# GpSimd waits for each group of indirect transfers to land before it issues the next

**Profiler page.** One profiled execution on the slowest core, in us unless ns is written; L12 is line 12 of the kernel. 1 busy time (PEld: TensorE's weight loads), 2 busy tenths in 40 slices (PEclk: granted clock), 3 DMA queues, 4 the chain that ended last, 5 costly groups with the idle time before them and its releaser, 6 DMA issues. The chain is left out here.

```text
span 7037.4 us, 85722 instructions
## 1 busy us (share of the span) xinstructions
PE 4223.8 (60%) x18026; PEld 2746.4 (39%) x18027; DVE 3143.4 (45%) x8308; ACT 857.9 (12%) x2517; POOL 3236.2 (46%) x3301
## 2 busy tenths in 40 slices
PE   6921111167899677777775658888888743333333
PEld 6800000022499534344434544444444433333322
DVE  6911111167697455555556771121211244444445
ACT  2200000011210011111110001010010012222221
POOL 0077777700000256666651005646646446666663
PEclk9965555588899787877777989998898855555555
DMA  4300000023477466666663537676676543323332
GB/s 122 88 17 2 2 2 11 2 56 93 145 258 262 149 181 173 181 174 183 174 186 86 145 115 253 215 241 212 209 244 210 180 120 72 72 70 74 74 70 57
DMA packets 564874, 910.99 MB, mean 129 GB/s; under 512 B 100563, under 2 KB 402664, under 8 KB 526004
## 3 DMA queue, kind: packets, MB, share of 16 engines
q1 hardware_dynamic: 459630, 742.44, 32.8%
q0 software_dynamic: 105024, 166.00, 10.4%
HBM read 677.34 MB, written 230.78 MB: 129 GB/s over the span
## 5 line engine op out<-in xcount | busy, mean ns | idle before, releaser
L2039 POOL DMA_INDIRECT l_edges_by_src<-l_by_src,src_i x816 | 790.7, 969 | 1474.7 <-POOLq L1773 984.1
L3029 POOL DMA_INDIRECT l_gathered<-l_table,l_st x816 | 778.3, 954 | 1007.4 <-issue 837.0
L402 POOL DMA_INDIRECT by_src<-src_rec,src_pos x784 | 820.8, 1047 | 542.4 <-DVEq L315 290.6
L2039 POOL DMA_INDIRECT l_edges_by_src<-l_q,src_i x816 | 780.2, 956 | 563.2 <-DVE l_scores L3169 243.2
L3098 PE MATMUL psum<-l_blocks,l_rows 128*128 128x512 f32 (+1 forms) x2016 | 886.9, 585 | 67.6 <-issue 64.7
L2133 PE MATMUL psum<-l_rows,l_edges_hot_t 128*128 x1632 | 427.4, 439 | 787.5 <-DVE l_scores L3169 637.2
L1938 PE MATMUL psum<-pair_hot_weight,pair_hot_dst 128*128 128x512 f32 x1200 | 739.9, 759 | 197.2 <-DVE pair_hot_dst L1928 95.8
L1170 PE MATMUL psum<-hot_block,hot_low_src 128*128 128x400 bf16 x1136 | 345.5, 425 | 658.3 <-issue 446.9
L2133 PEld LDWEIGHTS psum<-l_rows,l_edges_hot_t 128*128 128x128 f32 x1632 | 364.9, 318 | 857.7 <-issue 857.7
L3057 DVE TENSOR_SCALAR l_hot<-iota,l_loc,l_weight 128x128 f32<-128x128 f32 x816 | 225.0, 360 | 1030.4 <-DMA attr_space<-in_edge_attr 201.0
L1142 DVE TENSOR_SCALAR hot_block<-block_iota,visit_key 128x400 bf16<-128x400 f16 x1136 | 283.2, 325 | 791.5 <-remote 636.6
(11 more groups left out here) (561 smaller groups left out, 5231.1 us busy)
## 6 DMA issues: line engine op xcount, KB each, us to landing
l_blocks<-pair_blocks SPq DMA_DIRECT2D x216, 1024.0 KB
l_counts<-counts SPq DMA_DIRECT2D x67, 1600.0 KB, 7.0
pair_blocks<-pair_block SPq DMA_DIRECT2D x75, 1024.0 KB
l_edges_loc<-loc_by_tile SPq DMA_DIRECT2D x416, 128.0 KB
l_rows<-l_edges_by_src SPq DMA_DIRECT2D x204, 256.0 KB
l_sum_rows<-l_rows SPq DMA_DIRECT2D x204, 256.0 KB
counts<-count_rows SPq DMA_DIRECT2D x25, 1600.0 KB
attr_space<-in_edge_attr SPq DMA_DIRECT2D x14, 1568.0 KB
```

The source lines that it names most:

```text
L402: pool.indirect_dma_start(table, bass.IndirectOffsetOnAxis(ap=pos[:, e:e + 1], axis=0), rec[:, e, :], None).then_inc(s_out[g % R], 16)
L2039: pool.indirect_dma_start(a[:, r, g, :], None, table_src, bass.IndirectOffsetOnAxis(ap=k.src_i[:, n * G + g:n * G + g + 1], axis=0))\
L3029: pool.indirect_dma_start(sent[:, p, g, :], None, by_type, bass.IndirectOffsetOnAxis(ap=st[:, p, g:g + 1], axis=0))\
```

**Old kernel.**

| what | value |
|---|---|
| timed runs | 5618.65 us median (5617.66 to 5619.64) |
| span of the profiled execution | 7037.4 us |
| PE / DVE / ACT / POOL busy | 4223.8 / 3143.4 / 857.9 / 3236.2 us |
| indirect transfers of GpSimd, scatter | 784, 820.8 us busy |
| the same, two edge loops | 816 each, 790.7 and 780.2 us busy |
| mean granted TensorE clock | 0.749 |

**Reference program.**

```python
def _L0_gnn_ref(feat, src, dst):             # filter: three rounds of
    ...
        agg = jax.ops.segment_sum(scaled[src], dst, num_segments=N_NODES)
def _L1_gnn_ref(x, edge_index, W, att_src, att_dst, bias):   # attention, 8 heads
    ...
    e = jax.nn.leaky_relu(a_src[src] + a_dst[dst], NEG_SLOPE)
    m = jax.ops.segment_max(e, dst, num_segments=n)
    ...
    msg = h[src] * alpha[:, :, None]
    out = jax.ops.segment_sum(msg, dst, num_segments=n)
def _L2_gnn_ref(x, edge_index, edge_type, edge_attr, W1, b1, W2, b2, W3, b3):
    ...                                      # three rounds of
        x_j = xw[edge_type, col] * norm[:, None]
        out = jax.ops.segment_sum(x_j, row, num_segments=N) + b
def _L3_gnn_ref(nodes, edges, edge_index, ...):              # attention, 8 heads
    ...
    scores = jnp.einsum('ehd,ehd->eh', q[src], k[tgt]) / np.sqrt(HEAD_DIM)
    ...
    attended = weights[..., None] * v[tgt]
    agg = jax.ops.segment_sum(attended, tgt, num_segments=N).reshape(N, HIDDEN)
```

**Change tried.** In the scatter, every group after the first now waits for the transfers of the group before it instead of those of the group four before it. In both edge loops that wait is added to the ones that are there.

```diff
     for g in range(SENDS):
-        if g >= R:
-            pool.wait_ge(s_out[g % R], base + g // R * (16 * SEND))
+        if g > 0:
+            pool.wait_ge(s_out[(g - 1) % R], base + ((g - 1) // R + 1) * (16 * SEND))
+            pool.nop(nofuse=True)
         for e in range(g * SEND, (g + 1) * SEND):
...
                     pool.wait_ge(s_done, n + 1)
                     if keep_rows is not None:
                         pool.wait_ge(s_kept[r], i * 16 + 1)
+                if n > 0:
+                    pool.wait_ge(s_row[(n - 1) % R], ((n - 1) // R + 1) * (16 * G))
+                    pool.nop(nofuse=True)
                 for g in range(G):
```

**Effect.** New time over old: 1.2485, so slower.

| what | before | after |
|---|---|---|
| timed runs, median | 5618.65 us | 7014.87 us (7013.69 to 7016.05) |
| ratio | | 1.2485 (95% interval 1.2464 to 1.2506) |
| the profiled execution: own time, span | span 7037.4 us | 7013.69 us, 7011.9 us |
| mean granted TensorE clock, profiled execution | 0.749 | 0.732 |

The kernel became 1396 us slower, almost twice the 731 us that were forecast.

The account below looks back on a forecast made before the run. The prediction took GpSimd's transfer issue to pace the scatter and both edge loops, putting the added landing waits on the path: 5619 + 190 + 694 - 150 = about 6350 us, range 5950 to 6650.

Parts of the forecast that it names:

- 694 for the loops: Both edge loops: an added landing wait on the path at each group, 2 x 204 x 1.7 = 694 us.
- The direction and the path: Scatter and both edge loops: GpSimd sets the pace, so the added wait is on the path; chance of slower 0.76.
- That the timed runs hide other work beneath GpSimd's issues: Scatter and edge loops: in timed runs, other engines' work hides beneath the scatter and both loops run near GpSimd's pace.
- The rival in the prediction: Scatter: pauses free engines stalled beneath dense issue, the 685 us behind it mostly move under it; near 5300 us, faster 0.18.
- The prediction's reason: Scatter: VectorE and TensorE, busy 148 and 172 us in 1073, are slowed by traced execution while GpSimd issues.
- The price of a wait, 1.7 us: Start of the second edge loop: VectorE consumes the group 1.7 us behind the fourth gather's instruction; charged per group everywhere.
- the prediction's own 6.4 less 5.0 us: Second edge loop: a group costs 3 x 1.25 + 2.67 = 6.4 us with the wait, instead of four issues, 5.0 us.
- That the L1 loop hides 150 us of its share: First edge loop: with TensorE busy there too, about 150 us of its added wait should be hidden, an estimate.
- The scatter at 190 us: Scatter: the added landing wait is on the path, 112 groups x 1.7 = 190 us.

**Why the prediction went the right way and fell short by half.**

What the change did: GpSimd paces the scatter and both attention edge loops. The wait for the group just issued lays the landing, which used to run beneath the next issues, into GpSimd's own line of work. That is the main cause of the 1396 us: about 2.5 us for each of 406 waits in the two loops, and 387 us in the scatter. Last starts less first starts, from the second profile of the kernel before and the profile after:

| stage | before | after | difference |
|---|---|---|---|
| scatter, 112 groups of 7 | 1231.0 us | 1618.2 us | 387 us |
| L1 edge loop, 204 groups of 4 | 1035.8 us | 1566.7 us | 531 us |
| L3 edge loop, 204 groups of 4 | 1029.2 us | 1518.7 us | 490 us |
| span | 5609.1 us | 7011.9 us | 1403 us |

The three make 1408 us, so all of it is there, though the scatter's share is good to some 55 us only: in two profiles of kernels that leave it alone it took 1286 and 1285 us. In runs of their own, the waits in the scatter alone cost 351 us and those in the loops alone 1017. That waiting itself is the cause is shown by the kernel in which the same waits asked for the group two back: 5690.06 us, 0.6% above the kernel before beside it, against 25% with the wait on the last group.

The forecast's terms make 734 us: 190 for the scatter, 694 for the loops, less 150 that the L1 loop should hide. The direction and the path, a landing wait on the engine that sets the pace, were right. What failed is the size of the terms: in the profiles the loops grew by 1020 us, nothing of it was hidden, and the scatter grew by 387.

**That the timed runs hide other work beneath GpSimd's issues: right.** The prediction set aside the trace it had, since that spanned 7037 us where the timed runs took 5619. From the idle engines in it, it concluded that the loops really run near GpSimd's pace. The second profile confirms it: 5.08 and 5.04 us per group, four issues of 1.25 us. One reading of the first trace was off, though nothing in the sum rests on it: its loops started a transfer every 1.57 and 1.53 us (1280 and 1251 us over 816) and not every 1.25 to 1.37. The rival in the prediction, that the pauses would free the stalled engines and bring 5300 us, had nothing to gain, since they were not stalled. The prediction's reason, that tracing slows those engines, fell with the same profile: that trace spans 5609.1 us and the engines work.

**The price of a wait, 1.7 us: the step that failed.** It was read from the first group of the L3 loop, from the end of the last issue to VectorE's start. Carrying it into the sum was also inconsistent: the prediction's own 6.4 less 5.0 us gives 1.4. The source views of the kernel after show what GpSimd stood still for, first in the L1 loop and then in the L3 loop:

```profile
  DVE l_scores L2850: 573.1, 199
  issue: 198.2, 612
...
  DMA l_edges_by_src<-l_by_src,src_i: 10.7, 4
...
DMA to landing us min/median/max: 2.6/5.0/6.3
```

```profile
  issue: 737.2, 806
...
  DMA l_edges_by_src<-l_q,src_i: 9.2, 8
...
DMA to landing us min/median/max: 2.4/2.5/4.3
```

In L3 most waits stand under `issue`, where the profile names nothing that ended them. Of 746.4 us in all, 0.30 us belong to each of the 612 issues within groups. The rest is 2.8 us ahead of each of 203 groups instead of 0.30, so 2.5 us each; 203 of them make 501 us, and the loop grew by 490. In L1 it is 2.9 us (573.1 + 10.7 over 203), so 2.6 us more than 0.30, and 203 of them make 522 of the 531 us. The profile puts the L1 waits down to VectorE's `l_scores`, which starts on the same landing. GpSimd does wait for VectorE too, but for the group four back, and with the waits two groups back that took 45.6 us in the whole L1 loop. The trace's semaphore updates decide it: from the last update of a landing to GpSimd's next gather passed 0.83 us in L1 and 0.73 us in L3 (medians, 395 of 406 waits within 0.01 us), whenever VectorE started; in one group GpSimd went on 0.30 us ahead of it.

So two things were missing in the 1.7 us. The first is this restart: GpSimd issues again only 0.64 us after VectorE has started on the data in L3. No run shows what takes it that long. The second is that landings under way in the loop come later than the first one: VectorE used the data 2.7 us after the start of the last issue at the start of the loop, and 2.7 to 3.7 us after it in its middle. By the semaphore updates the last gather of a group landed 2.9 us after its start in L3 and 3.0 us in L1, on average.

The last line of each view gives landing times, from the start of the instruction, for the transfers that the profile could match: three of the four places in L3 and one of four in L1. The first three gathers of a group are among them, so the 5.0 us of L1 are not what GpSimd stood still for.

The Trainium skill, in DMA: Bandwidth & Descriptors, section Anatomy of one DMA — SWDGE (gpsimd) path, puts a fixed cost of about 2.0 us on each such transfer, most of it the wait for the target memory's receipt. The 2.5 us of L3 agree with that in size, and the 5.0 us of L1, with more traffic beside it, lie above.

**That the L1 loop hides 150 us of its share: wrong.** The term was an estimate that named no row, and the loop hid nothing. It grew by 531 us, more than L3, though TensorE is busy for most of it: GpSimd was the pace before, so TensorE's work was no cushion for GpSimd's waits.

**The scatter at 190 us (112 waits at 1.7 us): half of it.** With its waits alone the kernel took 351 us more, and in the profiles the scatter grew by 387 us. GpSimd's idle time accounts for 293 of them (320.0 + 211.4 us, against 238.7 before), its longer instructions for 94 (1087.3 against 993.3 us busy), one transfer of 108 us among them. A quiet group does cost what was forecast: late in the scatter, with every other engine idle, the idle time ahead of a group is 1.88 us instead of 0.30. While VectorE works, it is anything from 1.88 to 8.8 us. By the trace's semaphore updates that is the landing: the restart behind it is 0.74 to 0.75 us at all 111 waits. This is the timeline of the kernel after, GpSimd first in such a stretch and then where all is quiet:

```profile
730.56 3.73 POOL L403 DMA_INDIRECT by_src<-src_rec,src_pos  x1 [2.92 <-DMA by_src<-src_rec,src_pos]
734.59 2.69 POOL L403 DMA_INDIRECT by_src<-src_rec,src_pos  x1 [0.31 <-issue]
...
1522.45 0.96 POOL L403 DMA_INDIRECT by_src<-src_rec,src_pos  x1 [1.88 <-DMA by_src<-src_rec,src_pos]
1523.71 0.96 POOL L403 DMA_INDIRECT by_src<-src_rec,src_pos  x1 [0.30 <-issue]
```

**What to carry to other kernels.**

When one engine issues transfers and is the pace of a stage, a wait on the transfer it has just issued costs the landing plus the restart, here 2.5 us for each group of four in the L3 loop, at every group. The price isn't fixed: with a wait at every second group only, a wait in the L1 loop stood 4.9 us instead of 2.9. The same waits one group deeper in the queue cost 0.6% in all. Read that price from the middle of a loop, up to the issuer's next instruction and not up to the consumer's first; and before reading stages from a trace, lay its span beside the timed runs, as here 7037 beside 5619 us, since one execution can show a stall that the others don't have.

**What the runs showed of the hardware.**

**One transfer of GpSimd can be held up until a long stretch of VectorE ends.** VectorE has a train of 120 operations of 1.02 us back to back, each with two operands and its result in the on-chip memory. In the second profile of the kernel before, GpSimd goes on issuing beneath it, each transfer at 1.58 instead of 0.96 us:

```profile
1019.84 25.62 DVE L1344 SCALAR_TENSOR_TENSOR dist_term<-dist_hidden,wd_all,dist_term 128x784 f32<-128x784 f32 x27
1020.11 1.58 POOL L402 DMA_INDIRECT by_src<-src_rec,src_pos  x1 [0.30 <-issue]
1022.00 1.59 POOL L402 DMA_INDIRECT by_src<-src_rec,src_pos  x1 [0.31 <-issue]
```

In the kernel after, GpSimd was waiting for a landing when the train began:

```profile
1007.02 113.59 DVE L1345 SCALAR_TENSOR_TENSOR dist_term<-dist_hidden,wd_all,dist_term 128x784 f32<-128x784 f32 x120
1013.36 108.09 POOL L403 DMA_INDIRECT by_src<-src_rec,src_pos  x1 [5.95 <-DMA by_src<-src_rec,src_pos]
...
1121.76 0.96 POOL L403 DMA_INDIRECT by_src<-src_rec,src_pos  x1 [0.30 <-issue]
```

Its next transfer took 108 us and ended with the train. The kernel with the waits in the scatter alone shows the same (108.7 us). In the four profiles in which GpSimd did not pause there (the second one of the kernel before, waits in the loops only, at every or every second group, and waits two groups back) 61 transfers passed beneath the train and none took over 1.61 us. So the pause and the loss of the turn go together at this train, but a pause is not needed. In the kernel with waits in the loops only, 117 us behind the train, a transfer that followed the one before it after the usual 0.30 us took 22.6 us:

```profile
1237.38 22.58 POOL L402 DMA_INDIRECT by_src<-src_rec,src_pos  x1 [0.30 <-issue]
1260.26 0.96 POOL L402 DMA_INDIRECT by_src<-src_rec,src_pos  x1 [0.31 <-issue]
```

It too ended just behind a stretch of VectorE operations without a gap between them, which ran until 1259.1 us. With waits at every second group one took 9.4 us, and with the waits two groups back none took over 4.1 us. What decides who gets the turn, no run isolated. The Trainium skill, in SBUF — State Buffer, section SBUF: two separate sides, states that VectorE operations with two inputs in that memory and GpSimd operations that read it exclude each other at a shared pair of ports, the one that starts first holding it for the whole instruction. The longer transfers agree with an exclusion; here, though, it lasted over more than 100 instructions.

**TensorE's clock fell where it had to wait.** In the L1 loop its matmuls, 3036 of them without the waits and 3038 with, took 839.4 us at a mean granted clock of 0.87, and 1056.8 us at 0.75 with the waits. These are the windows of the kernel with the waits in the scatter alone and of the kernel after: start and end, length, busy time and number of instructions of TensorE, its weight loads, VectorE, ScalarE and GpSimd, then the granted clock, the DMA engines' busy share and GB/s.

```profile
2045.00:3080.00 1035.00, 839.43 (x3036) 465.19 (x3037) 692.30 (x2222) 249.32 (x591) 786.94 (x815) 0.87 0.79 217
```

```profile
2015.00:3583.00 1568.00, 1056.79 (x3038) 555.59 (x3038) 705.25 (x2223) 249.01 (x591) 785.64 (x816) 0.75 0.54 144
```

The mean lies between the two levels, 2.4 GHz and 1.2 GHz (0.5), and it fell where TensorE was made to wait for its work: ahead of the pair blocks' matmuls it idled 481.0 us in the kernel after and 177.6 us in the second profile of the kernel before. This cost the kernel next to nothing here, as GpSimd's waits account for 522 of the 531 us of the loop. In the L3 loop the clock stands at 0.50 with and without the waits, and TensorE's busy time is the same 487 us.
